# Half of a row moves from the dense path to the scattered path in a mixture of experts

## The diff under test

In the first mixture only the first half of row 0 stays dense (8 steps instead of 16); its second half is scattered with the other rows, worked on by the experts and gathered, ahead of row 1's gathers. The one-hot marks get a ninth tile in each row that holds the sum of the marks of all rows before it, made by one VectorE reduction per row, so that a count needs one matmul for the earlier rows instead of eight for each. The small products that make the convolution's filter lie among the dense steps that are left. On ScalarE and VectorE the calls of row 0's second half in the convolution move behind those of its first half, the Toeplitz product moves ahead of the second half, and one group of `keep_clock` has eight matmuls instead of five.

```diff
--- before.py
+++ after.py
@@ -879,7 +879,7 @@
     for name, shape, dt in (
             ("logit", [P, BT, EXPERTS], F32), ("top", [P, BT], F32), ("below", [P, 2, BT, EXPERTS], F32),
             ("prob", [P, 2, BT, EXPERTS], F32), ("ranked", [P, BT, EXPERTS], F32), ("first", [P, 2, BT], F32),
-            ("onehot", [P, BATCH, BT, EXPERTS], BF16),
+            ("onehot", [P, BATCH, BT + 1, EXPERTS], BF16),
             ("total", [P, BT], F32), ("cum", [P, BT, EXPERTS], F32), ("pos", [P, BT], F32), ("offset", [P, BT], F32),
             ("hot", [P, BT, EXPERTS], F32), ("pick", [EXPERTS, EXPERTS, P], BF16), ("minus", [P, 1], F32), ("put", [P, BATCH, BT], I32), ("row_logit", [P, BATCH, BT * EXPERTS], F32)):
         m[name] = plan.sb(name, shape, dt)
@@ -971,11 +971,11 @@
 
     def scattered(self, n):
 
-        return self.put_done[n], 16 * self.sent_tiles(n)
+        return self.put_done[n], 16 * len(self.sent_tiles(n))
 
     def sent_tiles(self, n):
 
-        return HT if n == 2 * BATCH - 1 else BT
+        return range(HT, BT) if n == 0 else range(HT) if n == 2 * BATCH - 1 else range(BT)
 
     def statistics(self, dve, n):
         if n < BATCH:
@@ -1032,7 +1032,7 @@
         dve.tensor_reduce(m["first"][:, q, :], m["ranked"][:, :, :], AX, ALU.max)
         dve.drain()
         need(dve, self.count_psum, 0 if n < BATCH else BATCH)
-        dve.tensor_tensor(m["onehot"][:, b, :, :], wide(m["first"][:, q, :]), rank, ALU.is_equal).then_inc(self.hot, 1)
+        dve.tensor_tensor(m["onehot"][:, b, 0:BT, :], wide(m["first"][:, q, :]), rank, ALU.is_equal).then_inc(self.hot, 1)
         dve.drain()
 
     def probabilities(self, act, n):
@@ -1046,11 +1046,10 @@
         m, b, at = self.m, n % BATCH, self.counts(n) * HALF
         counts = self.ps[:, at:at + BT * EXPERTS]
         need(pe, self.placed, n)
-        for row in range(b):
-            for i in range(BT):
-                pe.matmul(counts, m["ones"][:, :], m["onehot"][:, row, i:i + 1, :].broadcast_to([P, BT, EXPERTS]), start=row + i == 0, stop=False)
+        if b > 0:
+            pe.matmul(counts, m["ones"][:, :], m["onehot"][:, b, BT:BT + 1, :].broadcast_to([P, BT, EXPERTS]), start=True, stop=False)
         need(pe, self.hot, n + 1)
-        pe.matmul(counts, m["tri"][:, :], m["onehot"][:, b, :, :].rearrange("p i e -> p (i e)"), start=b == 0, stop=False)
+        pe.matmul(counts, m["tri"][:, :], m["onehot"][:, b, 0:BT, :].rearrange("p i e -> p (i e)"), start=b == 0, stop=False)
         for i in range(BT - 1):
             last = pe.matmul(self.ps[:, at + (i + 1) * EXPERTS:at + BT * EXPERTS], m["ones"][:, :],
                              m["onehot"][:, b, i:i + 1, :].broadcast_to([P, BT - 1 - i, EXPERTS]), start=False, stop=i == BT - 2)
@@ -1066,9 +1065,13 @@
         dve.tensor_reduce(m["total"][:, :], m["prob"][:, q, :, :], AX, ALU.add)
         dve.drain()
         dve.reciprocal(column(GATE), m["total"][:, :])
+        if b < BATCH - 1:
+
+            with self.plan.nc.allow_low_precision(reason="whole numbers up to 32"):
+                dve.tensor_reduce(m["onehot"][:, b + 1, BT, :], m["onehot"][:, b, :, :].rearrange("p i e -> p e i"), AX, ALU.add)
         need(dve, self.count_psum, n + 1)
         dve.tensor_tensor(m["cum"][:, :, :], bank(self.ps, self.counts(n))[:, 0:BT * EXPERTS].rearrange("p (i e) -> p i e", e=EXPERTS),
-                          m["onehot"][:, b, :, :], ALU.mult)
+                          m["onehot"][:, b, 0:BT, :], ALU.mult)
         dve.drain()
         dve.tensor_tensor(column(FACTOR), column(GATE), m["rstd"][:, self.use(n), tiles], ALU.mult)
         dve.tensor_reduce(m["pos"][:, :], m["cum"][:, :, :], AX, ALU.add)
@@ -1087,7 +1090,7 @@
     def scatter(self, pool, n):
         m, b = self.m, n % BATCH
         need(pool, self.placed, n + 1)
-        for i in range(self.sent_tiles(n)):
+        for i in self.sent_tiles(n):
             pool.indirect_dma_start(out=m["slots"][n // BATCH], out_offset=bass.IndirectOffsetOnAxis(m["put"][:, b, i:i + 1], 0),
                                     in_=m["x"][:, b * BT + i, :], in_offset=None).then_inc(self.put_done[n], 16)
 
@@ -1180,7 +1183,7 @@
 
     def sync(self, sp, layer, between=None):
         m = self.m
-        for b in range(layer == 0, BATCH):
+        for b in range(BATCH):
             sp.wait_ge(*self.router.scattered(layer * BATCH + b))
         for e in range(EXPERTS):
             n = layer * EXPERTS + e
@@ -1207,7 +1210,8 @@
     def gather(self, pool, b, h):
 
         m = self.m
-        if (b, h) == (1, 0):
+        if (b, h) == (0, 1):
+            pool.wait_ge(m["first_stored"], 16)
             pool.wait_ge(m["stored"][0], 16 * (BATCH - 1))
             pool.wait_ge(self.kept_back, 16 * EXPERTS)
         for i in range(h * HT, (h + 1) * HT):
@@ -1435,7 +1439,7 @@
             m[name] for name in ("d_rows", "d_rows_t", "d_hidden", "d_sum", "d_hot_t", "d_not_t"))
         self.pick, self.minus = m["pick"], m["minus"]
 
-        self.k, self.s0, self.t0, self.h0 = (2, 2 * EXPERTS, BT, 1) if ahead else (0, 0, 0, 0)
+        self.k, self.s0, self.t0, self.h0 = (1, EXPERTS, HT, 1) if ahead else (0, 0, 0, 0)
         if ahead:
             self.hot_psum, self.rows_psum, self.pre_psum, self.added, self.back_psum = (
                 ahead.hot_psum, ahead.rows_psum, ahead.pre_psum, ahead.added, ahead.back_psum)
@@ -1454,7 +1458,7 @@
         m = self.m
         dve.tensor_scalar(m["total"][:, :], m["pos"][:, :], float(CAP), None, ALU.is_lt)
         dve.drain()
-        dve.tensor_tensor(m["hot"][:, :, :], m["onehot"][:, self.n % BATCH, :, :], m["total"][:, :].rearrange("p (i o) -> p i o", o=1).broadcast_to([P, BT, EXPERTS]),
+        dve.tensor_tensor(m["hot"][:, :, :], m["onehot"][:, self.n % BATCH, 0:BT, :], m["total"][:, :].rearrange("p (i o) -> p i o", o=1).broadcast_to([P, BT, EXPERTS]),
                           ALU.mult).then_inc(self.hot, 1)
 
     def minus_one(self, dve):
@@ -1709,6 +1713,8 @@
 
     def first_statistics(self, dve, h):
 
+        if h:
+            dve.wait_ge(self.got[0][1], 16 * HT)
         statistics(dve, self.m, 1, 0, h * HT, HT).then_inc(self.moments, 1)
         self.normalize_first(dve, h)
 
@@ -1877,7 +1883,7 @@
     experts = Experts(plan, ps, m, router)
     conv = Conv(plan, ps, m, t, tr, experts.got)
 
-    dense = Dense(plan, ps, m, router, 0, (0, 1), 2, (3, 5), (3, 4), (6, 5), (1, 5))
+    dense = Dense(plan, ps, m, router, 0, (0,), 2, (3,), (3, 4), (6,), (1,))
     late = Dense(plan, ps, m, router, 2 * BATCH - 1, (1,), 6, (7,), (6,), (6,), (7,), dense)
     second = lambda b: BATCH + b
 
@@ -1894,7 +1900,7 @@
             need(sp, conv.x_done, b + 1)
             store_rows(sp, m, 1, b)
         experts.sync(sp, 1)
-        need(sp, late.done, 3)
+        need(sp, late.done, 2)
         store_last(sp, m)
         sp.wait_ge(m["stored"][1], 16 * BATCH)
         sp.wait_ge(m["last_stored"], 16)
@@ -1915,26 +1921,21 @@
         dense.steps(pe, 1, 2)
         m["tail"]["back"]()
         router.count(pe, 2)
-        dense.steps(pe, 2, 3)
-        dense.turn_rows(pe, 1)
-        dense.turn_marks(pe, 1)
-        dense.steps(pe, 3, 4)
+        dense.steps(pe, 2, 4)
         router.count(pe, 3)
+        pe.wait_ge(dense.marked, 1 + CREDIT)
+        pe.wait_ge(dense.hot_taken, 1 + CREDIT)
+        conv.filter_begin(pe)
         dense.steps(pe, 4, 6)
-        pe.wait_ge(dense.marked, 2 + CREDIT)
-        pe.wait_ge(dense.hot_taken, 2 + CREDIT)
-        conv.filter_begin(pe)
-        dense.steps(pe, 6, 9)
         conv.filter_middle(pe)
+        dense.steps(pe, 6, 7)
+        conv.filter_end(pe)
+        dense.steps(pe, 7, 8)
         dense.turn_back(pe, 0)
-        dense.steps(pe, 9, 12)
-        conv.filter_end(pe)
-        dense.steps(pe, 12, 16)
-        dense.turn_back(pe, 1)
         need(pe, router.placed, BATCH)
         need(pe, conv.mlp, 5)
         pe.wait_ge(dense.done, 1 + CREDIT)
-        experts.tensor(pe, 0, dense.done)
+        experts.tensor(pe, 0)
 
 
         need(pe, experts.rows_t, experts.mark(EXPERTS - 1))
@@ -1942,11 +1943,11 @@
         need(pe, experts.hidden, experts.mark(EXPERTS - 1))
         conv.streams(pe, 0, 0)
         pe.wait_ge(conv.u_done, conv.stream(0, 0, 0) + CREDIT)
-        keep_clock(pe, m, ps, 1, 5)
+        need(pe, experts.reply, experts.tiles(EXPERTS - 1))
+        conv.toeplitz_tensor(pe)
+        keep_clock(pe, m, ps, 1, 8)
         conv.transpose_first(pe, 1)
         conv.streams(pe, 0, 1)
-        need(pe, experts.reply, experts.tiles(EXPERTS - 1))
-        conv.toeplitz_tensor(pe)
 
         def to_router(b):
             router.transpose(pe, second(b), conv.x_done, b + 1)
@@ -2023,41 +2024,33 @@
         dense.take_hot(act, 0)
         router.probabilities(act, 1)
         dense.rectify(act, range(1, 2))
-        dense.normalize(act, 1)
         m["tail"]["take_logits"]()
         router.row_deviations(act, 2)
         dense.rectify(act, range(2, 3))
```

(28 more changed lines are left out.)

## The program it belongs to

```python
x = x + _L0_attn_a_ref(_layernorm(x), ...)   # scan
x = x + _L0_ffn_ref(_layernorm(x), ...)      # mixture 1
x = x + _L0_attn_b_ref(_layernorm(x), ...)   # convolution
x = x + _L0_ffn_ref(_layernorm(x), ...)      # mixture 2

def _L0_ffn_ref(inputs, Wr, br, W1, b1, W2, b2):
    x = inputs.reshape(N, D)                  # N = 4096, D = 128
    C = N // E                                # 512 places for each of E = 8 experts
    probs = jax.nn.softmax(x @ Wr + br, axis=-1)
    gate = jnp.max(probs, axis=-1, keepdims=True)
    idx = jnp.argmax(probs, axis=-1)
    mask = jax.nn.one_hot(idx, E)
    pos = (jnp.cumsum(mask, axis=0) * mask).astype(jnp.int32)
    mask = mask * (pos < C)                   # tokens past the capacity are dropped
    ...
    h = jax.nn.relu(einsum('ecd,edf->ecf', expert_in, W1) + b1[:, None, :])
    eo = einsum('ecf,efd->ecd', h, W2) + b2[:, None, :]
    out = einsum('ecd,nec->nd', eo, combine)

def _L0_attn_b_ref(...):
    u = causal 3-tap convolution of (x @ w_in + b_in)
    v = streams[2] * streams[0]; v = long convolution of v with a filter from a small MLP
    out = (v * streams[0]) @ w_out + b_out
```

## The kernel as it stood

| what | value |
|---|---|
| median of 3 runs | 452.02 us (451.95 to 452.49) |
| profiled execution, its time | 452.13 us |
| profiled execution, its span | 450.3 us |
| TensorE (PE) busy | 362.2 us, 80% |
| VectorE (DVE) busy | 341.0 us, 76% |
| ScalarE (ACT) busy | 240.9 us, 53% |
| GpSimd (POOL) busy | 286.2 us, 64% |
| scatters (L1091), 52 | 51.2 us |
| gathers (L1214), 24 | 24.4 us |
| dense steps, first matmul (L1538), 48 | 26.7 us |
| dense steps, last matmul (L1549), 48 | 26.6 us |

### Its profile

The page is one execution under the profiler, slowest core; times in us unless marked ns, Lnnn a source line. Parts: engine busy times, 40 slices in busy tenths (PEclk is TensorE's granted clock), DMA queues, the critical chain, the costliest instruction groups (busy, mean ns, idle before and its releaser), DMA issues.

```text
span 450.3 us, 5752 instructions
## 1 busy us (share of the span) xinstructions
PE 362.2 (80%) x1703; PEld 180.9 (40%) x1703; DVE 341.0 (76%) x769; ACT 240.9 (53%) x396; POOL 286.2 (64%) x196
## 2 busy tenths in 40 slices
PE   4898944395795888888899997878888889887983
PEld 3333410140340341252353435544465588534442
DVE  4799799999999999999673066776488996626542
ACT  2787846345665655662643335943679521346650
POOL 3142249799999999998067600027884656726776
PEclk9999976588889667769899999999969979999997
DMA  7213422297010010010031132421130202232301
GB/s 206 52 71 105 107 93 47 90 364 227 13 48 0 1 48 1 1 42 4 1 91 54 48 108 74 141 81 49 41 89 1 66 31 90 78 122 79 89 28 35
DMA packets 28555, 32.85 MB, mean 73 GB/s; under 512 B 5213, under 2 KB 20593, under 8 KB 28524
## 3 DMA queue, kind: packets, MB, share of 16 engines
q1 hardware_dynamic: 24268, 25.40, 18.5%
q0 software_dynamic: 3456, 6.31, 4.5%
q10 hardware_dynamic: 800, 0.78, 0.6%
HBM read 13.97 MB, written 19.38 MB: 74 GB/s over the span
## 4 chain that ended last, share of the span: by engine, by line
PE 30%; DVE 27%; issue 18%; POOL 10%; ACT 8%; DVEq 3%; DMA 3%; ACTq 1%; SPq 0%; POOLq 0%
DVE states L708 16%; POOL slots L1091 4%; PE ps L1538 4%; PE ps L1549 4%; POOL x L1214 3%; PE ps L1270 3%; ACT scaled L1318 2%; PE ps L1261 2%; PE ps L589 2%; PE ps L730 2%; PE ps L696 1%; PE ps L1541 1%; DVE stats L937 1%; PE ps L1254 1%; ACT hidden L1332 1%
## 5 line engine op out<-in xcount | busy, mean ns | idle before, releaser
L853 POOL TENSOR_TENSOR states<-states,c_rows 128x1024 f32<-128x1024 f32 x60 | 143.7, 2429 | 16.5 <-DVE states L708 16.2
L708 DVE TENSOR_TENSOR_SCAN states<-ps,inp 128x1024 f32<-128x1024 f32 x64 | 140.5, 2261 | 0.2 <-issue 0.2
L702 ACT ACTIVATE ps<-ps,bias_p,scale_p 128x1024 f32<-128x1024 f32 x64 | 75.0, 1177 | 62.8 <-PE ps L696 62.7
L696 PE MATMUL ps<-stack,sel 96*128 96x512 bf16 x128 | 48.1, 469 | 41.3 <-DVE states L708 40.9
L1091 POOL DMA_INDIRECT slots<-x,put x52 | 51.2, 984 | 35.8 <-DVE put L1085 21.3
L1214 POOL DMA_INDIRECT x<-answers,put x24 | 24.4, 1015 | 50.5 <-DMA answers<-reply 43.6
L1413 POOL DMA_INDIRECT out<-reply,home x32 | 32.0, 1001 | 18.6 <-DVE reply L1390 10.9
L696 PEld LDWEIGHTS ps<-stack,sel 96*128 96x128 bf16 x128 | 8.6, 103 | 79.6 <-DVE states L708 69.2
L730 PE MATMUL ps<-states,red 128*32 128x512 f32 x256 | 37.2, 689 | 0.2 <-POOL states L853 0.2
L1390 DVE SCALAR_TENSOR_TENSOR reply<-ps,rows,kept 128x128 f32<-128x128 f32 x64 | 18.5, 345 | 21.5 <-PE ps L1270 19.2
L1507 ACT ACTIVATE d_hidden<-ps,b 128x512 f32<-128x512 f32 x24 | 16.5, 686 | 29.4 <-PE ps L1541 29.2
(11 more groups left out here) (198 smaller groups left out, 680.4 us busy)
## 6 DMA issues: line engine op xcount, KB each, us to landing
slots<-zero SPq DMA_DIRECT2D x8, 528.0 KB
rows<-slots SPq DMA_DIRECT2D x16, 264.0 KB, 3.0
steps<-part SPq DMA_DIRECT2D x4, 768.0 KB, 3.3
stack<-steps SPq DMA_DIRECT2D x12, 256.0 KB, 4.2
answers<-x SPq DMA_DIRECT2D x4, 512.0 KB, 3.2
answers<-reply SPq DMA_DIRECT2D x8, 256.0 KB, 2.6
x<-in_x SPq DMA_DIRECT2D x3, 512.0 KB, 6.7
out<-x SPq DMA_DIRECT2D x3, 512.0 KB
```

The source lines that it names most:

```text
L696: last = pe.matmul(bank(ps, slot(b, u) + q), sel[0:PARTS * QUARTER, (g % QG) * P:(g % QG + 1) * P], stack[:, g // QG, bass.ds(b * SEQ + q ...
L702: act.activation(bank(ps, slot(b, u), 2), bank(ps, slot(b, u), 2), ACT.Exp, scale=m["scale_p"][:, group(u):group(u) + 1], bias=m["bias_p"] ...
L708: dve.tensor_tensor_scan(h[:, u * SEQ:(u + 1) * SEQ], bank(ps, slot(b, u), 2), inp[:, b * SEQ:(b + 1) * SEQ], 0.0, ALU.mult, ALU.add).then ...
L853: eng.tensor_tensor(h[:, u * SEQ:(u + 1) * SEQ], h[:, u * SEQ:(u + 1) * SEQ], c_rows[:, b * SEQ:(b + 1) * SEQ], ALU.mult).then_inc(done, 1)
```

## On the chip

New time over old: 1.0035, so close to no change.

The changed kernel took 454.39 us (median of 32 runs) where the kernel before took 452.56 us in as many runs beside it. The ratio is 1.0035, with a 95% interval of 1.0019 to 1.0051: slower by about 1.6 us. The median of before differs from the 452.02 us shown above because that one is of three runs only. Runs more than 1.5% above the fastest of their own kernel are left out of every ratio as disturbed; here that is one of the 32, at 480.8 us and a clock of 0.699.

The account below looks back on a forecast made before the run. TensorE was taken to set the pace where the change acts; until row 2's gather -8 +3 +5.2 gave about 0, then up to 1 us delay against 1 to 2 us gained: net 0.5 us earlier, 451.5 us, range 448.3 to 454.6.

Parts of the forecast that it names:

- The experts start about 8 us earlier: First expert tile on TensorE: rows requested about 258.5 us, landing and scaling 3.5 us, tile near 262.3, about 8 us earlier.
- The low clock costs the experts 3 us: First 6 us of experts, after some 10 us of TensorE idling: at 1.2 GHz the TensorE-ScalarE chain loses about 3 us.
- Four gathers take 5.2 us from the lead: Four more gathers ahead of row 1's, 1.31 us each, cost 5.2 us; sum until row 2 is gathered about 0.
- Row 0's late half comes 5 us later: Row 0's second-half statistics move from 298.03 to about 303 us; 4 us of slack before the addition leaves up to 1 us.
- Denser work avoids the low clock around 326 us: TensorE around 326 us: denser work might partly avoid the low clock, worth 1 to 2 us together with cheaper counts.
- The strongest way to the other side: Row 0's late half delays row 1's streams and first routing 3 us, experts start at low clock: 454.0 us.

## Afterwards

### Why the prediction was wrong

The forecast was 451.5 us, a little faster; it is slower, 454.39 us against 452.56, and the direction was wrong, though the range up to 454.6 us held the time.

Some words first. In the convolution each row's transposed input goes through matmuls (its streams), then through a 3-tap convolution on VectorE (its taps), a multiplication of two streams (its product), the long convolution on TensorE, a second multiplication on VectorE (its gating), the output matmuls, and VectorE's addition to the row.

**The main cause.** The change lets the experts start 9.3 us earlier and pays with the second half of row 0: once at hand on the chip when the experts ended, it now has to be gathered, and everything behind it in TensorE's list waits. TensorE stands idle for 7.7 us and comes to the half at 301.99 us, where it was 301.60 before: the lead is used up. Then the low clock adds to it. The granted clock is 0.50 from 297 to 312 us (the lower level, 1.2 GHz) where it was 1.00, row 0's streams take 3.8 us instead of 2.0 and sixteen unused matmuls 6.1 instead of 3.6, and from TensorE's start on the half to the gating it is 18.45 us instead of 15.13. With TensorE kept busy by 52 unused matmuls until the half arrived, nothing left out, that stretch took 15.49 us and the kernel 451.9 us (ratio to the kernel before 0.9986, where the change has 1.0035): 2.2 us come back with the clock, as much as the change loses in all (1.6 us). The interval of the 2.2 us is wide, 0.6 to 3.8, and it holds what the fill gained at the low stretch around 332 us too. With the four gathers and the wait for them left out the kernel took 449.7 us (0.9922), 5.1 us less: that is what gathering the half costs in all, low clock included. With the gathers out but the wait kept it took 453.17 us (1.0008), which puts most of it down to the wait; but in that run an addition on GpSimd met row 0's product and the gating came 1.8 us later than in the changed kernel, so the split is not a clean one.

The Trainium skill, "TensorE: Matmul & The Clock Gate", section "HAM oscillation — how this bites in real kernels", says that a wait for a DMA between bursts of matmuls can throttle the clock, so that the next burst starts cold. The traces agree: 0.50 behind the 7.7 us of idling, 1.00 in the same place when it was filled.

Point by point:

- *The experts start about 8 us earlier.* Right: 270.45 to 261.19 us, 9.3 us. The four added scatters did not hold GpSimd up; its last scatter started at 255.38 us where it had been 256.08.
- *The low clock costs the experts 3 us.* It came, with a granted clock of 0.50 to 0.54 from 259 to 266 us, but its price was mis-sized. From the first tile to the start of the last store of answers it is 28.8 us (261.19 to 289.97) where it was 27.5 (270.45 to 297.92): 1.3 us.
- *Four gathers take 5.2 us from the lead, so that nothing is left of it when row 2 is gathered.* The price is right: the first gather starts 7.9 us earlier (300.69 to 292.77), row 2's last 3.1 us earlier (320.39 to 317.28), so 4.8 us went. But 3 us of lead were left there, and not none.
- *Row 0's late half comes 5 us later, and 4 us of slack ahead of its addition swallow that but for 1 us at most.* This is the step that failed. The half's statistics came only 1.5 us later (298.03 to 299.54), so the arrival was better than forecast. What was put at nothing is what the wait does to TensorE: the low clock was charged to the experts alone, and behind this second wait it made the gating 3.7 us late (316.73 to 320.44). The slack was there and took that: the addition came 1.3 us earlier (325.36 to 324.02). But it was looked for at VectorE's addition and not in TensorE's list. There row 1's streams stand behind row 0's output; they had filled the wait for the gathers, and now started at 323.60 instead of 321.41 us and held up the router's transposes of row 0 (327.29 for 326.69), whose input had been ready since 325.21. The 3 us gained up to row 2's last gather were gone one step on.
- *Denser work avoids the low clock around 326 us, 1 to 2 us.* Only a part: 0.72 and 0.57 became 0.88 and 0.75, and the new low stretch from 297 to 312 us lies where the chain that ended last runs through TensorE.
- *The strongest way to the other side: row 0's late half pushes row 1's streams and the first routing by 3 us, 454.0 us.* That path is the right one, and its time is close. Its terms are not: the streams came 2.2 us later, the routing's transposes 0.6, and the low clock cost the experts 1.3 us and not 3. That the forecast missed by no more than 3 us is in part luck: up to row 2's last gather it was 3 us too dark, and behind it too bright by more than that.

Another suspect is not confirmed, nor wholly cleared. Ending its gathers earlier, GpSimd now adds a bias beside VectorE's taps of row 1, which take 7.39 us instead of 5.04. With the addition moved behind the product the taps were back at 5.04 us and the kernel still took 454.19 us (1.0029); but the addition then met later work of VectorE. With most of that addition left out the changed kernel gained 0.50% and the kernel before 0.30%: it costs time in either, here as a slower VectorE, there ahead of GpSimd's product. The part peculiar to the change, 0.2% or 0.9 us with some 0.4% to either side, can be neither shown nor ruled out, and it would be a good half of the loss. With the counts as before the kernel took 453.16 us (1.0024), no measurable difference. The moved filter products and the moved order of row 0's calls were not tried alone.

### What to carry to other kernels

When work moves from an engine's dense path to a detour through DRAM, follow the data that now arrives last through every in-order list behind it: slack at the place where it is used says nothing of the work that stands behind it on the engine that makes it. Ask what that engine does meanwhile. Here TensorE paid for the wait a second time by its clock (3.3 us up to the gating, the unused matmuls' own share included), and filling the wait up to the arrival brought the kernel back to the level of the one before; 40 unused matmuls, which ended 2.6 us short of it in the profiled execution, did not hold the clock there. Unused matmuls that stand behind such a wait run at the low clock too, and can then outlast what they were to bridge, here by 1.3 us. Where GpSimd's additions and VectorE's operations contended, moving one in time moved the bill.

### What was not expected of the hardware

- Row 1's taps on VectorE went from 5.04 to 7.39 us beside one GpSimd addition of 2.36 us over 128x1024 f32, and a product of 0.69 us took 3.06 beside one of 2.35: in both, nearly the whole addition was added. It is not so for every pair. In the kernel before, where the addition began during the last 0.4 us of the taps, the taps kept 5.04 us and the addition took 2.59; VectorE's statistics of a row kept their 1.64 us beside GpSimd's product of 2.35. Beside gathers, which GpSimd only issues, the taps keep their 5.04 us. The Trainium skill, "VectorE: DVE Perf Modes", section "Two Vector instructions with no wait between them", speaks of a second SBUF read interface of VectorE that is shared with GpSimd; the traces agree with a sharing, and no run here shows which port it is.
- The clock can be low again after a short gap: behind 8.8 us of unused matmuls and 2.6 us of idling (301.36 to 303.98 us), four stream matmuls took 3.78 us, as they did behind 7.7 us of idling; without the gap they took 1.98. The granted clock was 1.00 from 302 to 303 us, 0.75 in the next microsecond and 0.50 in the five behind it.
